# Expert blocks of 256 rows in place of 512, with two output banks, in a cross-attention and mixture-of-experts layer

## The diff under test

`ROWS` becomes 256, so that `RC` is 2, `PER` 16 and `BLOCKS` 39. The output of a block fills one whole PSUM bank, 6 or 7 in turn, and one of two buffers in SBUF; the two stores have a semaphore each. The loads of an expert's weights and their split are as before, per block.

```diff
-ROWS = 512
+ROWS = 256
 RC = ROWS // P
 BLOCKS = (2 * TOKENS + E * (ROWS - 1)) // ROWS
...
-            y = m("expert_out", [P, RC * D])
+            y = m("expert_out", [P, 2, RC * D])
...
-            y_out, places = sem("expert_out_stored"), sem("places_ready")
+            y_out, places = [sem(f"expert_out_stored{i}") for i in range(2)], sem("places_ready")
...
-            scalar_b = Steps(sem("scalar_block"), ["y0", "y1"])
+            scalar_b = Steps(sem("scalar_block"), ["y"])
...
-                def store(j):
-                    wait(sp, j, (scalar_b, "y1"))
-                    sp.dma_start(y_dram[bass.ds(j * ROWS, ROWS), :].rearrange("(p c) d -> p (c d)", p=P), y[:]).then_inc(y_out, 16)
+                def store(j, i, par):
+                    wait(sp, j, (scalar_b, "y"))
+                    sp.dma_start(y_dram[bass.ds(j * ROWS, ROWS), :].rearrange("(p c) d -> p (c d)", p=P),
+                                 y[:, par]).then_inc(y_out[par], 16)
...
-                    split_product(nc, psum[1 + f][:], (lambda a, c: w1s[:, par, a, f * P:(f + 1) * P], 1),
+                    split_product(nc, psum[1 + f][:, 0:ROWS], (lambda a, c: w1s[:, par, a, f * P:(f + 1) * P], 1),
                                   lambda m, c: rT[:, par, m, :]).then_inc(tensor_h.sem, tensor_h.one(f"h1_{f}"))
...
-                    wait(pe, j, (vector_b, f"low{f}"), (scalar_p, "w2_hi"), (pool_p, "w2_lo"), (scalar_b, "y1", 1))
+                    wait(pe, j, (vector_b, f"low{f}"), (scalar_p, "w2_hi"), (pool_p, "w2_lo"), (scalar_b, "y", 2))
                     for k in range(RC):
 
-                        last = split_product(nc, psum[6 + k // 2][:, (k % 2) * D:(k % 2 + 1) * D],
+                        last = split_product(nc, psum[6 + par][:, k * D:(k + 1) * D],
                                              (lambda a, c: Gs[:, f, a, k * P:(k + 1) * P], 1),
                                              lambda m, c: w2s[:, par, m, f, :],
-                                             start=f == 0 and k % 2 == 0, stop=f == FC - 1, skip=True)
+                                             start=f == 0 and k == 0, stop=f == FC - 1, skip=True)
...
-                    nc.scalar.copy(rT[:, par, 0], psum[0][:]).then_inc(scalar_p.sem, scalar_p.one("rT_hi"))
+                    nc.scalar.copy(rT[:, par, 0], psum[0][:, 0:ROWS]).then_inc(scalar_p.sem, scalar_p.one("rT_hi"))
...
-                    nc.scalar.activation(G[:, f], psum[1 + f][:], ACT.Gelu, bias=b1t[:, par, f:f + 1]).then_inc(
+                    nc.scalar.activation(G[:, f], psum[1 + f][:, 0:ROWS], ACT.Gelu, bias=b1t[:, par, f:f + 1]).then_inc(
...
-                    for h in range(2):
-
-                        act.wait_ge(y_out, 16 * j + 16)
-                        wait(act, j, (tensor_b, "h2_3"))
-                        nc.scalar.copy(y[:, h * 2 * D:(h + 1) * 2 * D], psum[6 + h][:]).then_inc(
-                            scalar_b.sem, scalar_b.one(f"y{h}"))
+                    act.wait_ge(y_out[this[2]], 16 * this[1] + 16)
+                    wait(act, j, (tensor_b, "h2_3"))
+                    nc.scalar.copy(y[:, this[2]], psum[6 + this[2]][:]).then_inc(scalar_b.sem, scalar_b.one("y"))
```

More of the change, by code:

```diff
@@ L208, in program @@
         used2 = sb(const, "used_blocks_before", [P, E, E])
+        number = sb(const, "block_number", [P, E, PER])
         blocks = sb(const, "blocks_of_expert", [P, 2, E])
@@ L1206, in _ @@
                 made(nc.vector.tensor_tensor(shift[:, 1, 1:E], shift[:, 0, 1:E], shift[:, 0, 0:E - 1], ALU.subtract))
-                made(nc.vector.tensor_tensor(used2[:], blocks[:, 0].unsqueeze(2).to_broadcast([P, E, PER]),
+                made(nc.vector.tensor_tensor(number[:], blocks[:, 0].unsqueeze(2).to_broadcast([P, E, PER]),
                                              num[:, BLOCK_OF].unsqueeze(1).to_broadcast([P, E, PER]), ALU.add))
-                made(nc.vector.scalar_tensor_tensor(used[:], used2[:], 1.0, used[:], ALU.add, ALU.mult))
+                made(nc.vector.scalar_tensor_tensor(used[:], number[:], 1.0, used[:], ALU.add, ALU.mult))
                 made(nc.vector.tensor_scalar(match[:], used[:].rearrange("p e k -> p (e k)"), cols[:, 8 + E * FC:9 + E * FC],
@@ L1322, in _ @@
                 sp.wait_ge(tables, TABLES)
-                sp.wait_ge(y_out, 16)
+                sp.wait_ge(y_out[1], 16)
                 sp.wait_ge(stored, stores_done(B - 1))
@@ L1335, in _ @@
                     load(2 * i + 2, 0)
-                    store(2 * i)
+                    store(2 * i, i, 0)
                     load(2 * i + 3, 1)
-                    store(2 * i + 1)
+                    store(2 * i + 1, i, 1)
                 load(BLOCKS - 1, 0)
                 for j in range(BLOCKS - 3, BLOCKS):
-                    store(j)
+                    store(j, j // 2, j % 2)
                 with sp.Fori(0, B // 4 - 1) as i:
@@ L1382, in _ @@
                 block_loop(pool, first, step)
-                pool.wait_ge(y_out, 16 * BLOCKS + 16)
+                pool.wait_ge(y_out[0], 16 * ((BLOCKS + 1) // 2) + 16)
+                pool.wait_ge(y_out[1], 16 * (BLOCKS // 2) + 16)
                 for q in range(4):
@@ L1491, in low_rows @@
                     wait(dve, j, (scalar_p, "rT_hi"))
-                    nc.vector.tensor_tensor(rT[:, par, 1], psum[0][:], rT[:, par, 0].bitcast(F32), ALU.subtract).then_inc(
+                    nc.vector.tensor_tensor(rT[:, par, 1], psum[0][:, 0:ROWS], rT[:, par, 0].bitcast(F32), ALU.subtract).then_inc(
                         vector_p.sem, vector_p.one("rT_lo"))
@@ L1563, in _ @@
                 firsts = [(x.sem, x.n) for x in (tensor_p, scalar_p, vector_p, pool_p, tensor_h, tensor_b, scalar_h, scalar_b, vector_b, vector_g, vector_t)]
-                firsts += [(y_out, 16)] + [(x, 16) for x in out_done]
+                firsts += [(y, 16) for y in y_out] + [(x, 16) for x in out_done]
                 for k, (raised, count) in enumerate(firsts):
```

## What the kernel has to compute

```python
x = x + xattn(layernorm(x), ctx)
hs = layernorm(x)
mla_out = self_attention(hs)                       # 16 x 256 x 256
probs = softmax(mla_out @ router_w + router_b)
topw, topi = top_k(probs, 2)                       # 2 of 8 experts
combine = sum(one_hot(topi, 8) * (topw / (topw.sum(-1) + 1e-8))[..., None], axis=-2)
h1 = gelu(einsum('bsd,edf->ebsf', mla_out, w1) + b1)   # 256 -> 512
h2 = einsum('ebsf,efd->ebsd', h1, w2) + b2             # 512 -> 256
x = x + hs + 0.3 * einsum('bse,ebsd->bsd', combine, h2)
```

## The kernel as it stood

| | before |
|---|---|
| median of 3 runs | 1809.43 us |
| lowest, highest | 1807.93, 1838.67 us |
| the profiled execution's own time | 1807.79 us |
| its span in the profile | 1806.0 us |
| PE busy | 1541.3 us (85%) |
| DVE busy | 1166.1 us (65%) |
| ACT busy | 900.7 us (50%) |
| POOL busy | 421.6 us (23%) |

### One profiled run, no edit

One profiled execution on the slowest core, in us unless ns is written; L12 is line 12 of the kernel. 1 busy time (PEld: TensorE's weight loads), 2 busy tenths in 40 slices (PEclk: granted clock), 3 DMA queues, 4 the chain that ended last, 5 costly groups with the idle time before them and its releaser, 6 DMA issues. The chain is left out here.

```text
span 1806.0 us, 37029 instructions
## 1 busy us (share of the span) xinstructions
PE 1541.3 (85%) x11068; PEld 1309.5 (73%) x11068; DVE 1166.1 (65%) x2519; ACT 900.7 (50%) x2515; POOL 421.6 (23%) x459
## 2 busy tenths in 40 slices
PE   5689899999999999999999999999997649999800
PEld 4577787778787878788788788787886537787700
DVE  3256766777667667676767766767665537767634
ACT  2247464656555464746465655646463325555400
POOL 0121212112121203121211212121212023333276
PEclk9896978787786969687878878696967569999955
DMA  7100000000000000000000000000000054444355
GB/s 218 66 9 7 26 0 25 0 25 3 22 6 19 20 6 25 0 25 0 25 2 23 3 22 6 19 20 0 18 1 13 13 160 157 144 151 154 114 179 170
DMA packets 63764, 85.76 MB, mean 47 GB/s; under 512 B 14344, under 2 KB 42896, under 8 KB 63536
## 3 DMA queue, kind: packets, MB, share of 16 engines
q1 hardware_dynamic: 57120, 69.96, 12.0%
q0 software_dynamic: 5312, 12.98, 2.4%
q10 hardware_dynamic: 1296, 2.36, 0.3%
HBM read 55.97 MB, written 29.31 MB: 47 GB/s over the span
## 5 line engine op out<-in xcount | busy, mean ns | idle before, releaser
L534 POOL TENSOR_TENSOR probs<-probs,invs 128x480 f32<-128x480 f32 x128 | 125.6, 986 | 746.7 <-DVE invs L989 746.7
L747 PE MATMUL bank<-ident,fprobs 128*128 128x128 f32 x1024 | 253.9, 404 | 0.8 <-ACT fprobs L882 0.8
L1052 DVE TENSOR_REDUCE fnegmax<-bank 128x2 f32<-128x512 f32 x256 | 173.7, 689 | 121.8 <-PE bank L739 118.5
L882 ACT ACTIVATE fprobs<-bank,fnegmax 128x256 f32<-128x256 f32 x512 | 208.1, 478 | 61.8 <-DVE fnegmax L1052 33.5
L889 ACT CAST fPT<-bank 128x512 f16<-128x512 f32 x256 | 149.2, 590 | 126.4 <-PE bank L747 84.3
L847 ACT ACTIVATE probs<-bank,negmax 128x120 f32<-128x120 f32 x512 | 178.6, 376 | 39.9 <-DVE negmax L984 39.9
L747 PEld LDWEIGHTS bank<-ident,fprobs 128*128 128x128 f32 x1024 | 173.8, 205 | 28.6 <-ACT fPT L889 13.0
L949 DVE TENSOR_TENSOR fPT<-bank,fPT 128x512 f16<-128x512 f32 x256 | 172.5, 680 | 34.2 <-ACT fPT L889 34.2
L739 PE MATMUL bank<-QK 32*128 32x256 f32 x512 | 170.6, 448 | 11.5 <-ACT QK L875 10.6
L148 PE MATMUL moe_bank<-w_parts,gelu_parts 128*128 128x256 f32 x1104 | 150.2, 290 | 19.8 <-DVE gelu_parts L1499 19.8
L148 PEld LDWEIGHTS moe_bank<-w_parts,gelu_parts 128*128 128x128 f32 x1104 | 137.2, 192 | 38.2 <-DVE gelu_parts L1499 37.7
(11 more groups left out here) (227 smaller groups left out, 2900.7 us busy)
## 6 DMA issues: line engine op xcount, KB each, us to landing
w_raw<-in_L_ffn_w SPq DMA_DIRECT2D x23, 512.0 KB, 3.9
experts_scratch<-expert_out SPq DMA_DIRECT2D x23, 512.0 KB, 2.6
rows_in<-rows_scratch SPq DMA_DIRECT2D x23, 256.0 KB, 2.6
w_raw<-w_scratch SPq DMA_DIRECT2D x23, 256.0 KB, 2.7
w_raw_all<-in_L_ffn_w SPq DMA_DIRECT2D x4, 1024.0 KB, 15.9
x_in_tile<-in_x SPq DMA_DIRECT2D x16, 256.0 KB, 2.6
x_plus_bo<-in_x SPq DMA_DIRECT2D x16, 256.0 KB, 2.8
resid_scratch<-resid SPq DMA_DIRECT2D x16, 256.0 KB, 2.3
```

Source lines behind the costliest of these rows:

```text
L534: nc.gpsimd.tensor_tensor(at, at, invs[:, j].unsqueeze(2).to_broadcast([P, 4, T]), ALU.mult).then_inc(pool_x.sem, pool_x.one(f"probs{j}"))
L747: last = nc.tensor.transpose(to[:, k * S + c * P:k * S + (c + 1) * P], fprobs[:, h % 4, c, k * P:(k + 1) * P], ident[:])
L882: last = nc.scalar.activation(fprobs[:, h % 4, c], tile_of(f"f:sc{h}")[:, c * S:(c + 1) * S], ACT.Exp, bias=fneg[:, c, h:h + 1])
L1052: nc.vector.tensor_reduce(fneg[:, :, h], tile_of(f"f:sc{h}")[:].rearrange("p (c s) -> p c s", c=SC), AX, ALU.max, negate=True).then_inc(ve ...
```

## On the chip

Slower: a run takes 3.2% more time than it did.

The change makes the kernel slower: the ratio of its time to that of the kernel before is 1.0325, 95% interval 1.0305 to 1.0346, which at 1808 us is 59 us. The medians over all executions are 1897.48 us (1865.91 to 1902.03) against 1809.4 us (1806.17 to 1838.67). The time that the attention takes ahead of the expert stage differs by over 30 us between executions (it ended at 1477.1 us in the profile after and at 1442.5 us in the one before, on equal code), so the ratio is taken over the faster executions of each kernel, and the expert stages are compared by their own lengths, from SyncE's first work on a load of rows to the gate of GpSimd's first gather.

What follows compares the result with a forecast made beforehand. It took the expert stage as bound by a once-per-block loop of waits through all engines, not total TensorE work: 39 x 7.4 = 289 us against 240, 49 more, some 3 back at the ends: 1855 us, 80% range 1822 to 1885.

Steps and rivals of the forecast that it cites:

- the hold sets the loop: Expert stage, 512 rows: VectorE's 2.62 us cast looks held until GpSimd's 2.46 us w2 subtraction ends, on the once-per-block loop.
- The new loop: Expert stage, 256 rows: one block's loop of waits was to take 7.4 us, down from 10.44 us, 39 times.
- end of the transposition to the start of the subtraction: First part of the loop: row cast and two gelus lose half their columns, 3.40 us falls to 2.65 us.
- the subtraction: GpSimd's subtraction for w2 on the loop: same size per block whatever the rows, stays at 2.46 us.
- rest of the cast, and VectorE's next subtraction: On the loop after GpSimd's subtraction: the held cast's tail and VectorE's subtraction behind it, about 0.55 us.
- TensorE's products to the end of the transposition: TensorE's part of the loop: 3.52 us with 512 rows, said to halve to 1.75 us.
- The loads as a risk: w2's 512 KB load, issued behind an earlier block's output copy, may be late: 8 us per block, 1880 us.
- The cast slips in ahead of the subtraction: Strongest rival: VectorE's cast precedes GpSimd's subtraction, loop about 6.2 us, 1810 us, no change; within 2% had chance 0.27.
- The ends: Start and end of the expert stage: a smaller first and last block give back some 3 us.
- Attention and gathers as they are: Outside the loop of blocks: attention and the gathers were to stay as they are.
- The second output bank: Output of a block: the second bank takes away a wait that isn't on the loop; no size given.

## Looking back

### Why the prediction was right on the cause and 12 us short on the size

**The main cause, shown.** Each block splits and loads a whole expert's weights whatever its rows, and 39 blocks do so instead of 23. On the loop of a block lies GpSimd's subtraction for w2, 2.45 us in both kernels, beside which a cast of VectorE is held: it takes 2.62 us with 512 rows and 2.46 us with 256, and a like cast alone 0.42 and 0.28 us. So the loop fell only from 10.44 to 7.78 us where the blocks rose from 23 to 39: 63.3 us more, less 2.9 us at the two ends of the stage, 60.4 us of expert stage, against 59 us of the whole kernel. With that subtraction only moved behind the cast, nothing left out, the stage fell by 42.1 us. With GpSimd's subtractions moved to VectorE it fell by 39.8 us, and with the loads also issued ahead of the wait for the output copy by 87.4 us, to 230.3 us, and the kernel took 0.983 of the time before (interval 0.978 to 0.988). With 512 rows and the subtractions on VectorE the stage took 223.8 us: without the hold and the late loads, smaller blocks cost 6.5 us and not 60.4.

**That the hold sets the loop: right.** It had been read from the cast ending just after the subtraction. The Trainium skill, page "SBUF — State Buffer", section "Who interferes with whom", says that VectorE in a 2-port mode and GpSimd exclude each other for the whole of an instruction. By that rule a cast issued 0.1 us behind the subtraction waits for its end, and the traces agree: the cast ended 0.27 us after it with 512 columns and 0.15 us after it with 256, and took 1.38 us when the subtraction was cut to 1.35 us. That the cast ran in such a mode is inferred: 256 more columns cost it 0.14 us (0.28 to 0.42 us), and a subtraction on VectorE 0.27 us (0.42 to 0.69 us).

**The new loop, 7.4 us forecast, 7.78 us measured: the sizes were short.** Four terms, measured in one block:

| term | forecast | measured |
|---|---|---|
| end of the transposition to the start of the subtraction | 2.65 us | 2.76 us (1602.62 to 1605.38) |
| the subtraction | 2.46 us | 2.44 us |
| rest of the cast, and VectorE's next subtraction | 0.55 us | 0.66 us (1607.82 to 1608.48) |
| TensorE's products to the end of the transposition | 1.75 us | 1.93 us (1608.48 to 1610.41) |

The largest miss is TensorE's part: it was halved from 3.52 us, as were other durations, though each has a part that does not shrink with its columns (twelve matmuls of the last products took 1.69 us and six take 0.98 us; a pair of gelus went from 1.27 to 0.84 us, not 0.64). The miss of 0.38 us, times 39 blocks, is 15 us; 1855 + 15 = 1870 us, where 1.0325 x 1808 gives 1867 us.

**The loads as a risk, at 8 us a block: not in this kernel.** Issued ahead of the wait for the output copy, with the hold in place, they left the stage at 316.8 us (317.7). But the limit lay just below: with GpSimd's subtractions on VectorE and the loads as they were, two blocks took 13.7 us, waiting for a load issued behind the output copy, and the stage 277.9 us. So the loads set 6.8 us a block, under the loop that the hold set, and not 8 us above it. (39 blocks of 8 us would have made 1877 us with the 3 us of the ends, which the 1880 us leave out.)

**The cast slips in ahead of the subtraction, 6.2 us a block and no change: did not happen, by 0.13 us.** The cast was issued at 1605.51, the subtraction at 1605.38. With GpSimd's subtraction made to wait for the cast, a block took 6.66 us, not 6.2; the subtraction then held the next block's first cast (2.22 us) and a wait of 1.16 us for a load came in before every second block. The stage stayed 18 us longer than with 512 rows before the change.

**The ends, 3 us back: right** (2.9 us). **Attention and gathers as they are: right** (90.0 against 89.9 us from the first gather to the end; the lowest execution less the expert stage is 1548 against 1549 us). **The second output bank, said to lift no wait on the loop:** neither the chain of the kernel before (1540 to 1585 us) nor that of the kernel after (1600 to 1612 us) has a wait for the output copy, but a kernel without the bank was not run; this stays argued.

### What to carry to other kernels

Before cutting a tile, list what each block does that doesn't scale with the tile (loads and splits of weights, issues, fixed costs), find whether one of them lies on the loop that closes once per block, and multiply it by the number of blocks. A VectorE instruction whose end follows a GpSimd instruction's end, and which is far longer than its twins, is likely held, as it was here (2.46 against 0.28 us): try moving one of the two, or their order, before changing sizes. And ask for the next limit below the one that you remove: here an early load was worth 0.9 us with the hold and 47.6 us without. Read the granted clock beside each wait too: with the hold gone and the loads late it fell to 0.50 after TensorE's wait in every second block.

### What the runs showed of the hardware that was not expected

Not only casts are held. A VectorE TENSOR_TENSOR of 128x512 with both inputs in SBUF took 0.69 us in the kernel before and, beside GpSimd's subtractions, 2.83 us in the kernel after. From the timelines of before and of after:

```profile
1474.10 0.69 DVE L1550 TENSOR_TENSOR regions_begun<-regions_begun,row_shift 128x512 f32<-128x512 f32 x1
```

```profile
1505.27 4.01 POOL L1371 TENSOR_TENSOR w_parts<-w_raw,w_parts 128x512 fp32r<-128x512 f32 x2 [2.33 <-ACT w_parts L1452]
...
1507.01 2.83 DVE L1550 TENSOR_TENSOR regions_begun<-regions_begun,row_shift 128x512 f32<-128x512 f32 x1
```

The same section of the Trainium skill's page "SBUF — State Buffer" says that a VectorE instruction with two SBUF inputs contends with a GpSimd instruction that reads SBUF; this row agrees: the subtraction issued first, at 1506.95, ended at 1509.29, and VectorE's, issued at 1507.01, at 1509.84.

VectorE doing GpSimd's 3.7 us of subtractions itself paid although VectorE was the busier engine (60.8 against 38.5 us of 80): its two take 0.69 and 1.22 us, and the holds go. The stage fell by 33.5 us with 512 rows and 39.8 us with 256.

A load of 2 KB issued 0.56 us behind one of 512 KB landed after 3.76 us. The same load has a median of 3.7 us in the kernel after, and of 1.7 us in the one whose loads were issued early, where 4.3 us lay between the two issues (1603.60 and 1607.94). That it could land sooner ahead of the 512 KB was not tried.

With GpSimd's subtractions on VectorE and the loads as they were, 256 rows, the granted clock was 0.50 (1.2 GHz) from 1613 to 1615 us, after TensorE had been idle for 1.73 us, and six matmuls of 128x256 took 1.48 us in place of 0.88 us. This recurs in every second block, and has by an estimate 16 us of that kernel's stage of 277.9 us.
